# Row numbers in a PSUM bank and 16-bit counting arrays in a graph layer kernel

## The diff under test

- The row numbers 0 to 127 are copied once into a PSUM bank (biota), and the sort's one-hots read them there in place of the SBUF constants.
- To free that bank, the attention's key sums accumulate in the transposes' bank (btr), beside the small counting products; message products use three banks, not four, in all turns of sorting (turns 0 to 23, before: 0 to 11), and then four.
- The counting arrays M and S, the bucket numbers (now a full array) and the keys are int16.
- The one-hots and values that were built for turns past the end are left out; chunk 2's turns are unrolled on VectorE and TensorE; the counting steps are placed at other messages of the turn.

```diff
-        M = sb("M", [P, NB, CC + 1], f32, c0)
-        S = sb("S", [P, NB, CC + 1], f32, c0)
+        M = sb("M", [P, NB, CC + 2], i16, c0)
+        S = sb("S", [P, NB, CC + 2], i16, c0)
+        number = sb("number", [P, NB, CC], i16, c0)
+        key = sb("key", [P, EC], i16, c0)
...
-        btr, bkq, bvs, bkv, bm0, bsort, bm1, bm2 = B
+        btr, bkq, bvs, biota, bm0, bsort, bm1, bm2 = B
...
         def region(turn, k):
-            if isinstance(turn, int) and turn <= KV_TURN:
+            if turn < 3 * TL:
                 bank = (bm0, bm1, bm2)[(turn * HU + k // 2) % 3]
             else:
-                bank = (bkv, bm0, bm1, bm2)[k // 2 % 4]
+                bank = (biota, bm0, bm1, bm2)[k // 2 % 4]
...
+            v.tensor_copy(biota[:, 0:P], iota)
+            v.tensor_copy(number[:, :, :], cs[:, C_IOTA:C_IOTA + NB].unsqueeze(2).broadcast_to([P, NB, CC]))
+            v.memset(M[:, :, 0:2], 0)
...
             def buckets(c):
-                TTo(M[:, :, 1:CC + 1], lohi[:, 1, ds(c * CC, CC)].unsqueeze(1).broadcast_to([P, NB, CC]),
-                    cs[:, C_IOTA:C_IOTA + NB].unsqueeze(2).broadcast_to([P, NB, CC]), ALU.is_equal)
+                TTo(M[:, :, 2:CC + 2], key[:, ds(c * CC, CC)].unsqueeze(1).broadcast_to([P, NB, CC]), number[:, :, :], ALU.is_equal)
...
                 for tab, dst_ in ((0, L[:, j0:j1, :]), (1, O[:, b, 0:n, :])):
-                    last = TTo(dst_, cs[:, C_IOTA:C_IOTA + P].unsqueeze(1).broadcast_to([P, n, P]),
+                    last = TTo(dst_, biota[:, 0:P].unsqueeze(1).broadcast_to([P, n, P]),
                                lohi[:, tab, ds(turn * SORT + j0, n)].unsqueeze(2).broadcast_to([P, n, P]), ALU.is_equal)
...
-                    mm(bkv[:, h * D:h * D + P + 1], kq[0:rows_, r, h * P:(h + 1) * P], vs[0:rows_, r, h, 0:P + 1], start=False, stop=False, skip_group_check=True)
+                    mm(btr[:, h * kvw:(h + 1) * kvw], kq[0:rows_, r, h * P:(h + 1) * P], vs[0:rows_, r, h, 0:P + 1], start=False, stop=False, skip_group_check=True)
...
                 if k % 2 == 0:
-                    after(pe, "message_added", turn * U + k + 1 - (6 if isinstance(turn, int) and turn <= KV_TURN else 8))
+                    after(pe, "message_added", turn * U + k + 1 - (6 if turn < 3 * TL else 8))
...
                         if k == KV_AT[a]:
+                            if read is not None and a == 0:
+                                after(pe, *read)
                             KVQ(t)
```

More of the change, by code:

```diff
@@ L36 @@
 STATS_AT = 5
-KQ_AT, PASS1_AT, V_AT, KV_AT = (0, 7), (2, 9), (3, 10), (6, 13)
+KQ_AT, PASS1_AT, V_AT, KV_AT = (0, 7), (2, 9), (3, 10), (8, 14)
 COUNT_AT, TABLE_AT = (13, 14, 16, 17, 18, 19), 21
@@ L49 @@
 EDGES = EC + SORT
-assert FRONT + PAIR * KV_TURN == TT and (KV_TURN + 1) * HU % 3 == 0 and TL < KV_TURN < 2 * TL and KV_TURN + TT // 2 < 3 * TL + 2 and TT % 4 == 1 and CC * NCH == EC and ST % U == 0 and SORT * (ST // U) == CC
+assert FRONT + PAIR * KV_TURN == TT and 3 * TL * HU % 3 == 0 and TL < KV_TURN < 2 * TL and KV_TURN + TT // 2 < 3 * TL + 2 and TT % 4 == 1 and CC * NCH == EC and ST % U == 0 and SORT * (ST // U) == CC
 C_ID, C_IOTA, C_NEG, C_INV, C_SLOT, C_ROW, C_LN, C_AT, CW = 0, 128, 256, 384, 384 + TT, 385 + TT, 386 + TT, 387 + TT, 388 + TT
 def gps_layer(nc, x, src, dst, ew, wA, wm, rows, cols, gate_w, gate_b, w1, b1, w2, b2, cst, out):
-    f32, i32, u32, bf16 = mybir.dt.float32, mybir.dt.int32, mybir.dt.uint32, mybir.dt.bfloat16
+    f32, i32, u32, bf16, i16 = mybir.dt.float32, mybir.dt.int32, mybir.dt.uint32, mybir.dt.bfloat16, mybir.dt.int16
     ALU, ACT, AX = mybir.AluOpType, mybir.ActivationFunctionType, mybir.AxisListType
@@ L206, in gps_layer @@
         B = [ctx.enter_context(nc.psum_tensor(f"bank{i}", [P, 512], f32)) for i in range(8)]
-        btr, bkq, bvs, bkv, bm0, bsort, bm1, bm2 = B
+        btr, bkq, bvs, biota, bm0, bsort, bm1, bm2 = B
+        kvw = P + 1
+        c_total, c_beyond, c_tiles = 260, 292, 324
         bt, by, bh = bkq, bvs[:, 0:D], bvs[:, D:2 * D]
@@ L568, in mix_gelu, with turn_act @@
                 last.then_inc(s["mix_gelu"], 1)
-            def turn_act(sort_turn, start, finish):
+            def turn_act(sort_turn, start, finish, end=False):
                 if finish is not None:
@@ L578, in turn_act @@
                         mix_norm(start)
-                    values(sort_turn + 1, j)
+                    if not end:
+                        values(sort_turn + 1, j)
                 mix_x1T(start)
@@ L592, in _ @@
             turn_act(KV_TURN + TL, 0, None)
-            with act.Fori(KV_TURN + 1, (NCH - 1) * TL) as turn:
+            with act.Fori(KV_TURN + 1, (NCH - 1) * TL - 1) as turn:
                 turn_act(turn + TL, turn - KV_TURN, turn - KV_TURN - 1)
+            turn_act(NCH * TL - 1, ONE - 1, ONE - 2, end=True)
             for h in range(2 * TL - 2):
@@ L688, in _ @@
             dve.drain()
-            v.tensor_copy(lohi[:, 1, 0:EC], srci[:, :])
+            v.tensor_copy(key[:, :], srci[:, :])
             STT(eid[:, 0:EC], dsti[:, :], float(P), loi[:, :], ALU.mult, ALU.add)
@@ L693, in buckets @@
             def buckets(c):
-                TTo(M[:, :, 1:CC + 1], lohi[:, 1, ds(c * CC, CC)].unsqueeze(1).broadcast_to([P, NB, CC]),
-                    cs[:, C_IOTA:C_IOTA + NB].unsqueeze(2).broadcast_to([P, NB, CC]), ALU.is_equal)
+                TTo(M[:, :, 2:CC + 2], key[:, ds(c * CC, CC)].unsqueeze(1).broadcast_to([P, NB, CC]), number[:, :, :], ALU.is_equal)
             def bucket_counts(c):
                 dve.drain()
-                v.tensor_reduce(nb_[:, :], M[:, :, 1:CC + 1], AX.X, ALU.add)
+                v.tensor_reduce(nb_[:, :], M[:, :, 2:CC + 2], AX.X, ALU.add)
                 dve.drain()
@@ L704, in bucket_starts @@
                 after(dve, "counts_product", c)
-                total, beyond = bcount[c][:, D:D + NB], bcount[c][:, D + 32:D + 32 + NB]
+                total, beyond = bcount[c][:, c_total:c_total + NB], bcount[c][:, c_beyond:c_beyond + NB]
                 TS(pad[:, :], total, float(P - 1), None, ALU.add)
@@ L723, in bucket_starts @@
                 dve.drain()
-                TTo(M[:, :, 0], upto[:, :], nb_[:, :], ALU.subtract)
+                TTo(M[:, :, 1], upto[:, :], nb_[:, :], ALU.subtract)
                 TS(dcol[:, :], ident, endb[:, 30:31], None, ALU.mult).then_inc(s["tile_buckets"], 1)
                 dve.drain()
-                TTo(M[:, 1:NB, 0], M[:, 1:NB, 0], upto[:, 0:NB - 1], ALU.subtract)
+                TTo(M[:, 1:NB, 1], M[:, 1:NB, 1], upto[:, 0:NB - 1], ALU.subtract)
             def running_places():
@@ L735, in own_places @@
                 dve.drain()
-                TTo(S[:, :, 1:CC + 1], S[:, :, 1:CC + 1], M[:, :, 1:CC + 1], ALU.mult)
+                TTo(S[:, :, 2:CC + 2], S[:, :, 2:CC + 2], M[:, :, 2:CC + 2], ALU.mult)
             def places(c):
@@ L743, in places @@
                     dve.drain()
-                    TTo(S[:, 0:half, 1:CC + 1], S[:, 0:half, 1:CC + 1], S[:, n - half:n, 1:CC + 1], ALU.add)
+                    TTo(S[:, 0:half, 2:CC + 2], S[:, 0:half, 2:CC + 2], S[:, n - half:n, 2:CC + 2], ALU.add)
                     n -= half
                 dve.drain()
-                STT(lc, S[:, 0, 1:CC + 1], -1.0, S[:, 1, 1:CC + 1], ALU.add, ALU.add)
+                STT(lc, S[:, 0, 2:CC + 2], -1.0, S[:, 1, 2:CC + 2], ALU.add, ALU.add)
                 dve.drain()
@@ L760, in tile_table @@
                 after(dve, "buckets_product", c)
-                v.tensor_copy(btab[0:1, ds(c * P, ST)], bcount[c][0:1, D + P:D + P + ST]).then_inc(s["buckets_known"], 1)
+                v.tensor_copy(btab[0:1, ds(c * P, ST)], bcount[c][0:1, c_tiles:c_tiles + ST]).then_inc(s["buckets_known"], 1)
             def x_stats(i):
@@ L786, in onehot, with onehot_ahead @@
                 for tab, dst_ in ((0, L[:, j0:j1, :]), (1, O[:, b, 0:n, :])):
-                    last = TTo(dst_, cs[:, C_IOTA:C_IOTA + P].unsqueeze(1).broadcast_to([P, n, P]),
+                    last = TTo(dst_, biota[:, 0:P].unsqueeze(1).broadcast_to([P, n, P]),
                                lohi[:, tab, ds(turn * SORT + j0, n)].unsqueeze(2).broadcast_to([P, n, P]), ALU.is_equal)
                 last.then_inc(s["onehot_edges"], 1)
+            def onehot_ahead(turn, b):
+                turn, b = following(*following(turn, b))
+                if turn < NCH * TL:
+                    onehot(turn, b)
             steps = (buckets, bucket_counts, bucket_starts, lambda c: running_places(), lambda c: own_places(), places)
@@ L834, in kv_sums @@
                 after(dve, "q_transposed", TT - 1)
+                after(dve, "counts_product", 3)
                 for h in range(2):
@@ L837, in kv_sums @@
                         p0 = 32 * k
-                        v.tensor_copy(KV[p0:p0 + 32, h, p0:p0 + 32], bkv[p0:p0 + 32, h * D + p0:h * D + p0 + 32])
-                        v.tensor_copy(KV[p0:p0 + 32, h, P + k:P + k + 1], bkv[p0:p0 + 32, h * D + P:h * D + P + 1])
```

(40 more changed lines are left out.)

## The computation

```python
xn = _layernorm(x)
support = xn @ weight
msgs = support[edge_col] * edge_val[:, None]
gnn = segment_sum(msgs, edge_row, num_segments=3125) + b
...
x = x + gnn + mix(xn)          # q,k = elu(.)+1; kv = k^T v; layer norm; gelu MLP; layer norm
x = x + moe(_layernorm(x))     # top 2 of 16 experts, relu MLP of width 512, layer norm
```

## Where the time went without the edit

| | |
|---|---|
| median of 3 runs | 1187.1 us (1181.28 to 1188.72) |
| profiled execution, its time / its span | 1186.26 / 1184.0 us |
| busy share PE / DVE / ACT / POOL | 80% / 74% / 47% / 60% |
| chain that ended last, by engine | PE 41%, DVE 17%, POOL 13%, issue 12%, DMA 11% |
| first gather of g / last messages | about 131 us / about 830 us |
| DVE one-hots L and O (L787) | 143.0 us together in 196 instructions |
| DVE adds of a PSUM product (L931) | 512 of 415 ns |

### Its profile

One profiled execution on the slowest core, in us unless ns is written; L12 is line 12 of the kernel. 1 busy time (PEld: TensorE's weight loads), 2 busy tenths in 40 slices (PEclk: granted clock), 3 DMA queues, 4 the chain that ended last, 5 costly groups with the idle time before them and its releaser, 6 DMA issues.

```text
span 1184.0 us, 20527 instructions
## 1 busy us (share of the span) xinstructions
PE 950.5 (80%) x4866; PEld 761.0 (64%) x4866; DVE 873.0 (74%) x2661; ACT 556.3 (47%) x1546; POOL 715.6 (60%) x685
## 2 busy tenths in 40 slices
PE   1697899898898788898888787788349999999910
PEld 0486677676676566676666565566229999999910
DVE  7979489888789889798788698777744555555557
ACT  0785655554555464565655344442513333333322
POOL 0000577877777877777777777776024655666546
PEclk9999999899999899899999799999659999999965
DMA  6031334333534333544434855545625777776662
GB/s 217 18 117 67 96 100 116 89 108 112 104 110 124 90 113 106 104 119 125 151 123 123 158 181 178 177 114 94 192 79 161 214 211 211 210 212 210 186 237 101
DMA packets 101318, 164.58 MB, mean 139 GB/s; under 512 B 17252, under 2 KB 69582, under 8 KB 101123
## 3 DMA queue, kind: packets, MB, share of 16 engines
q0 software_dynamic: 30720, 83.99, 27.9%
q1 hardware_dynamic: 70530, 79.81, 20.5%
HBM read 139.03 MB, written 24.72 MB: 138 GB/s over the span
## 4 chain that ended last, share of the span: by engine, by line
PE 41%; DVE 17%; POOL 13%; issue 12%; DMA 11%; DVEq 3%; ACT 2%; POOLq 0%; SPq 0%; ACTq 0%
POOL g L422 13%; PE bank L1589 10%; PE bank L1597 9%; DMA g<-support,idxw 9%; PE bank L1422 7%; PE bank L1386 5%; DVE xa L931 3%; PE bank L1362 2%; PE bank L1356 1%; PE bank L1580 1%; DVE sel L862 1%; DVE O L787 1%; DVE S L744 1%; PE bank L1572 1%; DVE nmr L1297 1%
## 5 line engine op out<-in xcount | busy, mean ns | idle before, releaser
L422 POOL DMA_INDIRECT g<-support,idxw x512 | 539.4, 1053 | 284.7 <-DVE idxw L859 143.9
L1422 PE MATMUL bank<-g,sel 128*128 128x256 f32 x1024 | 318.9, 406 | 93.6 <-DMA g<-support,idxw 79.9
L1422 PEld LDWEIGHTS bank<-g,sel 128*128 128x128 f32 x1024 | 180.1, 195 | 175.1 <-DMA g<-support,idxw 123.1
L931 DVE TENSOR_TENSOR xa<-xa,bank 128x256 f32 x512 | 212.2, 415 | 65.2 <-PE bank L1422 53.3
L1386 PE MATMUL bank<-OV,L 128*128 128x256 f32 x832 | 241.4, 391 | 21.4 <-ACT OV L509 16.9
L1386 PEld LDWEIGHTS bank<-OV,L 128*128 128x128 f32 x832 | 159.5, 195 | 52.7 <-ACT OV L509 26.0
L862 DVE TENSOR_SCALAR sel<-cs,win 128x128 f32<-128x128 f32 x512 | 174.6, 356 | 9.1 <-issue 8.2
L507 ACT ACTIVATE OV<-O,wt 128x128 f32<-128x128 f32 x421 | 161.9, 390 | 30.1 <-DVE O L787 30.0
L509 ACT ACTIVATE OV<-O,eid 128x128 f32<-128x128 f32 x389 | 151.4, 389 | 0.0
L638 ACT ACTIVATE hT<-bank,b1s 128x128 f32<-128x128 f32 x256 | 73.0, 368 | 148.2 <-PE bank L1589 148.2
L1589 PEld LDWEIGHTS bank<-x2T,w1c 128*128 128x128 f32 x1024 | 126.6, 195 | 3.2
(11 more groups left out here) (243 smaller groups left out, 1237.1 us busy)
## 6 DMA issues: line engine op xcount, KB each, us to landing
w2s<-in_w SPq DMA_DIRECT2D x64, 512.0 KB, 4.2
g<-support,idxw POOLq DMA_INDIRECT x512, 3.0
w1s<-in_w SPq DMA_DIRECT2D x16, 512.0 KB, 4.4
mr<-mixrec SPq DMA_DIRECT2D x25, 256.0 KB
w1s<-y_rows SPq DMA_DIRECT2D x4, 1024.0 KB, 10.1
mixrec<-qT SPq DMA_DIRECT2D x25, 128.0 KB, 2.3
xn<-u SPq DMA_DIRECT2D x5, 640.0 KB, 4.1
mixrec<-xr SPq DMA_DIRECT2D x12, 256.0 KB, 2.1
```

What stands on the lines that cost most here:

```text
L422: pool.indirect_dma_start(out=g[:, j, :], out_offset=None, in_=support[:, :], in_offset=bass.IndirectOffsetOnAxis(ap=idxw[:, j:j + 1], axi ...
L931: TTo(xt(b), xt(b), region(turn, k), ALU.add).then_inc(s["message_added"], 1)
L1422: mm(region(turn, k), sel[:, k, :], g[:, k, :], start=True, stop=True).then_inc(s["message_product"], 1)
```

## Expected

GpSimd's gathers were taken to set the pace between 131 and 830 us, TensorE close behind. Gains of 18 us (one-hots), 6 us (counting, chunks 0 and 1) and 4 us (loop) summed to 28 us: 1159 us, range 1142 to 1180 us.

## Measured

New time over old: 0.9761, so faster.

| | before | after |
|---|---|---|
| median | 1186.91 us (4 runs, 1181.28 to 1188.72) | 1157.81 us (4 runs, 1156.59 to 1159.94) |
| ratio after / before | | 0.9761, 95% interval 0.9735 to 0.9788 |
| profiled execution, span | 1184.0 us | 1156.6 us |
| first gather of g | 128.56 us | 123.17 us |
| first gather to end of the last (512) | 697.48 us | 675.83 us |

The last three rows are read from the timelines of GpSimd and add up to the span. Of the 27.4 us between the spans, 5.4 lie ahead of the first gather, 21.6 between the first and the last gather, 0.4 behind.

What follows compares the result with a forecast made beforehand.

Steps and rivals of the forecast that it cites:

- GpSimd sets the pace from the first gather to the last: Between 131 and 830 us: 512 undisturbed gathers need about 640 of 700 us, excess some 55 us is most of the rest.
- What holds a gather is a VectorE instruction with both inputs in SBUF, and one input in PSUM frees it: Gather loop: long gathers lie beside such instructions; with row numbers in PSUM, one-hots keep their length and block no gather.
- The one-hots' part of the excess, read from four turns, is 27 us: From 252 to 336 us: 4.7 us of excess, 1.1 us a turn, 27 us in the 24 turns building one-hots.
- Two thirds of it, 18 us, reach the time, since TensorE is nearly full: Sorting turns: TensorE, 92% busy from 200 to 300 us, follows close behind, so 18 us of the one-hots' excess counts.
- 16 bits are worth 6 us ahead of the loop and 4 in it: Counting: some 4.4 us saved per chunk; 6 us together for chunks 0 and 1, 4 us from shorter blocking in the loop.
- The first term: Counting in 16 bits for chunk 0, bare on the path, and chunk 1, in part: 6 us together.
- The second: Counting in 16 bits inside the gather loop: the two other counts block shorter, worth 4 us.
- The sum tree was to halve: Counting in 16 bits: compare, mask and sum tree halve, reduce and scan do not; some 4.4 us for each chunk.
- Banks, waits, dropped one-hots and unrolled turns are worth nothing: Whole kernel: dropped one-hots and unrolled turns worth nothing visible; banks and waits had no term in the sum.
- its way to the slow side: Turns 12 to 23: three message banks and key-sum waits tie TensorE to VectorE's additions, about 1 us a turn lost: 1200 us.

Runs made afterwards that it cites:

- L alone from SBUF: The changed kernel with only the first one-hot of each pair reading the row numbers from SBUF, the second still from PSUM: 1160.78 us, ratio 0.9738 to before.

## Review

### Why the prediction was right, and where it missed

The prediction was 1159 us; the kernel took 1157.8 us. **The main cause of the gain is that the sort's one-hots no longer hold up GpSimd's gathers.** GpSimd issues 512 gathers one behind the other and they set the pace of 700 us. An undisturbed one takes 0.945 us; what one takes beyond that is called held here. With only the row numbers put back into SBUF the changed kernel took 1178.95 us, 21.1 us more, and 58 gathers were again held for 28.2 us until a one-hot ended; with them in PSUM none was. The one-hots themselves took 0.73 us either way. Counting in 16 bits is the smaller part, 11.6 to 14.8 us.

- *GpSimd sets the pace from the first gather to the last.* Right, with one stretch excepted: the loop (from 128.56 to 826.04 us before) is 512 gathers of 0.945 us with 0.30 us between them, 639 us, plus what gathers are held and what GpSimd waits. Before that was 56.2 + 2.6 us (697.5 us measured), after it 26.5 + 10.9 (675.8). The exception is the first of the four chunks of edges, at whose end TensorE sets the pace: from the first gather to the first of the second chunk it took 181.9 us before and 180.3 after. The second and the third chunk took 8.6 and 9.8 us less, the last, beside which nothing is sorted, 1.7.
- *What holds a gather is a VectorE instruction with both inputs in SBUF, and one input in PSUM frees it.* Right. Row numbers from another SBUF tile, in another type, brought the held gathers back (30.1 us, and 1182.81 us). With only the first one-hot of each pair in SBUF 8.7 us were held, about a third and not half, and a gather got going between the two of a pair: the hold ends with the instruction. "Who interferes with whom" in the Trainium skill's SBUF — State Buffer says that a VectorE instruction with two SBUF inputs contends with a GpSimd instruction that reads SBUF, and that the ports they share are an exclusive lock. The traces agree: a gather was held 0.65 us, to the end of the one-hot with both inputs in SBUF, and then ran beside the one that reads PSUM. That it is the reading of the gather's indices from SBUF that waits is argued and not shown.
- *The one-hots' part of the excess, read from four turns, is 27 us.* Near: 24.1 us by matching all 512 gathers to what ended as they got going.
- *Two thirds of it, 18 us, reach the time, since TensorE is nearly full.* Right in size, 21.1 us with 16-bit counting beside it and 18.0 (1190.59 - 1172.56) without, and the reason holds: between the kernel with the row numbers back in SBUF and the changed one, 24.8 us fewer were held in all and the loop gained 17.7. Some 7.4 us came back as gaps (3.5 to 10.9 us), most of it ahead of turn 8, the first 16 gathers of the second chunk, where 0.9 us of gap became 6.3. There TensorE was still sorting that chunk without a pause, and GpSimd had no indices until the sorted edges were out. With one-hots and counting both put back and the new banks kept the gap was 1.2 us, so it takes the faster gathers to open it.

The 25 us in which the sort of the second chunk ends, kernel before then changed, show it: PE, PEld, DVE, ACT and POOL busy us (instructions), granted clock, DMA share, GB/s.

```profile
282.00:307.00 25.00, 25.00 (x113) 19.97 (x112) 18.07 (x52) 12.37 (x37) 19.32 (x19) 1.00 0.45 110
```

```profile
275.00:300.00 25.00, 25.00 (x115) 20.01 (x114) 16.73 (x49) 12.28 (x37) 16.48 (x18) 1.00 0.56 106
```

In both kernels TensorE is busy 25.00 of 25 us at the full granted clock, so this stretch can't get shorter by faster gathers. GpSimd's busy time fell from 19.32 to 16.48 us: it had issued what it had indices for and waited.

- *16 bits are worth 6 us ahead of the loop and 4 in it.* The first term was right: the first gather came 5.4 us earlier. The second was mis-sized: 7.1 us in the loop. With the counting alone put back to float32 the kernel took 14.8 us more, not 10; with the one-hots in SBUF as well the same step cost 11.6. Compare and mask went from 2.87 to 1.51 us and held gathers for 3.1 us in place of 8.5; the scan stayed at 5.68 us and still holds one gather for about 5 us in each of the two chunks counted in the loop. The sum tree was to halve and went from 3.13 to 1.88 us, so that a chunk's counting fell by 4.0 us and not by 4.4, and the copy of the bucket numbers (2.85 us, once) was not in the sum. "Mode 2×_1P" in the Trainium skill's VectorE: DVE Perf Modes asks for 16-bit values at step 1 on 4-byte boundaries for two results a cycle, and the new array of bucket numbers and the pad column give just that; the trace agrees with 1.9 times the speed in compare and mask.
- *Banks, waits, dropped one-hots and unrolled turns are worth nothing.* This step failed. With the one-hots and the counting both put back, the kernel took 1190.59 us against 1186.16 beside it: these parts cost 4.4 us (2.0 to 7.0). The prediction had the banks and waits only as its way to the slow side, at about 1 us a turn or 24 in all, and nothing of them in the sum. The profile shows no single place for it, and which part costs it was not tried.

The sum came out because two errors went opposite ways: the operand and the 16 bits together gave 32.8 us (1190.59 - 1157.81) where 28 were forecast, and the rest took about 4 back.

### What to carry to other kernels

Where GpSimd issues indirect DMAs back to back and sets the pace, look at the gathers' spread and not at their mean: the long ones name the VectorE instruction that ends as they get going. Then try one input of the longest two-input VectorE instructions in PSUM. Here it was tried on the one-hots alone; it left their length at 0.73 us and took a bank from another use. Of what the gathers got back, 17.7 of 24.8 us reached the loop, with TensorE 92% busy from 200 to 300 us. Give the bank that is given up a price in the sum: all that had to be rearranged for it, with the other small edits, cost 4.4 us.

### What the runs showed of the hardware

- The hold is not a slowdown of the gather but a wait for a VectorE instruction's end, and it has no exception away from that instruction's start. In five kernels (the one before, one-hots from SBUF, both put back, another SBUF tile, L alone from SBUF) 205 gathers started 0.04 us or more behind the start of a one-hot with both inputs in SBUF and 0.15 us or more ahead of its end. All 205 were held until 0.125 us ahead of its recorded end, to within 0.015 us. Beside one-hots that read PSUM it was 149 gathers in three kernels (the changed one, counting in float32, O from PSUM), and none was held.
- Held time need not go with the work that causes it: with the first one-hot of each pair reading two SBUF inputs 8.7 us were held, with both 28.2 us.
- Who is held when both start at nearly the same time is not told by the recorded starts. A gather that started 20 ns behind a one-hot took its 0.95 us, while the one-hot took 0.75 us in place of 0.68. Of 48 gathers recorded 0.04 to 0.07 us ahead of a pair with all inputs in SBUF (four kernels), 13 were held for 1.21 to 1.22 us, through both one-hots, and 35 were not held.
- A long two-input instruction can stop the gathers for nearly its full length: the gather beside the 5.68 us scan took 5.99 us. The int16 scan and reduce are no faster than in float32 (the scan 5679 ns over 2650 elements in both, the reduce 2862 ns in int16 and in float32), where `tensor_tensor` went from 2869 to 1515 ns.

```profile
218.17 5.99 POOL L426 DMA_INDIRECT g<-support,idxw  x1 [0.30 <-issue]
...
217.73 5.68 DVE L740 TENSOR_TENSOR_SCAN S<-M 128x2650 int16<-128x2650 int16 x1
```

- The one-hots took 723 to 730 ns with the row numbers as float32 in SBUF, bfloat16 in SBUF or float32 in PSUM.
